# FP4 feed-forward: gate and up from unscaled four-bit codes, with scales applied to partial sums on VectorE

## The reference, cut to the part that the change touches

The last of the four stages is a gated feed-forward with four-bit weights. Each group of 128 inputs of an output has one scale.

## Time and profile before

| What | Before |
|---|---|
| median of three runs | 3637.9 us (3635.45 to 3652.6) |
| profiled execution: its own time, its span | 3638.45 us, 3636.4 us |
| TensorE busy, whole span | 3136.3 us (86%) |
| VectorE busy, whole span | 2145.2 us (59%) |
| ScalarE busy, whole span | 1129.8 us (31%) |
| GpSimd busy, whole span | 920.0 us (25%) |

### The profile page before, as it was taken

One profiled execution on the slowest core, in us unless ns is written; L12 is line 12 of the kernel. 1 busy time (PEld: TensorE's weight loads), 2 busy tenths in 40 slices (PEclk: granted clock), 3 DMA queues, 4 the chain that ended last, 5 costly groups with the idle time before them and its releaser, 6 DMA issues. The chain is left out here.

```text
span 3636.4 us, 70836 instructions
## 1 busy us (share of the span) xinstructions
PE 3136.3 (86%) x28608; PEld 1789.6 (49%) x28608; DVE 2145.2 (59%) x4148; ACT 1129.8 (31%) x2102; POOL 920.0 (25%) x716
## 2 busy tenths in 40 slices
PE   4799999999998637999988888888888589999998
PEld 2577767677677503444434443444344234444443
DVE  4555755756654367888886666676667472333322
ACT  3134232332341144333333334333443232222221
POOL 0111211311211106777762111111111051111111
PEclk9899899999997558999999899999999899999999
DMA  2000110100000042000000000000000140000000
GB/s 87 13 13 2 37 36 3 36 10 29 25 2 25 24 153 90 0 0 0 0 1 21 1 2 1 2 2 2 1 2 1 36 109 13 12 12 12 12 12 24
DMA packets 40880, 78.24 MB, mean 22 GB/s; under 512 B 4104, under 2 KB 8968, under 8 KB 40584
## 3 DMA queue, kind: packets, MB, share of 16 engines
q1 hardware_dynamic: 40584, 74.06, 6.3%
HBM read 57.27 MB, written 16.78 MB: 20 GB/s over the span
## 5 line engine op out<-in xcount | busy, mean ns | idle before, releaser
L2622 DVE SCALAR_TENSOR_TENSOR fp_h<-fp_up,fp_silu 128x512 f32<-128x512 f32 x88 | 60.8, 691 | 395.2 <-PE fp_up L2511 199.6
L2129 ACT ACTIVATE ra_prob<-ra_t 128x512 f32<-128x512 f32 (+3 forms) x512 | 196.7, 438 | 167.1 <-PE ra_t L2008 163.5
L2239 DVE TENSOR_REDUCE ra_mx<-ra_s 128x1 f32<-128x128 f32 x448 | 194.1, 474 | 85.0 <-PE ra_s L1983 81.0
L2580 POOL TENSOR_TENSOR fp_h_lo<-fp_h,fp_h_hi 128x512 f16<-128x512 f32 x88 | 108.3, 1231 | 516.5 <-ACT fp_h_hi L2557 516.5
L1190 DVE SCALAR_TENSOR_TENSOR da_acc<-da_b,da_taps,da_acc 128x511 f32<-128x511 f32 (+2 forms) x216 | 160.3, 744 | 117.7 <-ACT da_acc L909 112.0
L1629 PE MATMUL tf_y<-tf_w,tf_h_hi 128*128 128x512 bf16 x512 | 195.3, 381 | 32.7 <-DVE tf_h_lo L1752 32.5
L1650 PE MATMUL tf_z<-io_xT_hi,tf_w 128*128 128x512 f16 x512 | 195.6, 382 | 9.9 <-PEq L1487 9.9
L1705 POOL TENSOR_TENSOR tf_sq<-tf_h 128x512 f32<-128x512 f32 x120 | 178.6, 1488 | 85.8 <-DVE tf_h L1747 84.6
L1651 PE MATMUL tf_z<-io_xT_lo,tf_w 128*128 128x512 f16 x512 | 195.4, 382 | 0.0
L1630 PE MATMUL tf_y<-tf_w,tf_h_lo 128*128 128x512 bf16 x512 | 194.7, 380 | 0.0
L2509 PE MATMUL fp_gate<-io_xT_hi,fp_w_hi 128*128 128x512 f16 x352 | 135.3, 384 | 45.1 <-POOL fp_w_lo L2433 24.0
(11 more groups left out here) (379 smaller groups left out, 8184.8 us busy)
## 6 DMA issues: line engine op xcount, KB each, us to landing
fp_words<-fp_words SPq DMA_DIRECT2D x33, 256.0 KB
da_x_in<-x SPq DMA_DIRECT2D x8, 1024.0 KB, 5.5
da_x_res<-x SPq DMA_DIRECT2D x8, 1024.0 KB, 5.5
mixed<-da_x_res SPq DMA_DIRECT2D x8, 1024.0 KB, 4.3
io_x<-mixed SPq DMA_DIRECT2D x8, 1024.0 KB, 13.4
out<-io_x SPq DMA_DIRECT2D x8, 1024.0 KB, 4.3
fp_scl<-fp_scales SPq DMA_DIRECT2D x33, 128.0 KB
tq_stage<-W_fc_T SPq DMA_DIRECT2D x16, 256.0 KB, 5.1
```

The source lines that it names most:

```text
L2129: act.activation(wedge(j, e, k), t_ps[step(j, k, e) % RING][:, k * P:T], ACT.Exp, scale=SCORE_SCALE).then_inc(ev["exp_done"].sem, 1)
L2239: dve.reduce_max(mx[:, j % 2, t, e:e + 1], banks[e][:, 0:(t + 1) * P], AX).then_inc(ev["mx_ready"].sem, 1)
```

```diff
-        w_hi, w_lo = s.sb("w_hi", [P, JC, KINDS, W], F16), s.sb("w_lo", [P, JC, KINDS, W], F16)
-
-        words, scl = s.sb("words", [P, LOADS, W], I32), s.sb("scl", [P, LOADS, W], F16)
+        w_gu = s.sb("w_gu", [P, JC, 2, W], F16)
+        w_hi, w_lo = s.sb("w_hi", [P, JC, W], F16), s.sb("w_lo", [P, JC, W], F16)
+        NPART = 2 * KC
+        scl16, gu_scl = s.sb("scl16", [P, JC * NPART], F16), s.sb("gu_scl", [P, JC * NPART], F32)
 ...
+            if m >= 2 and is_down(m - 2):
+                d = (m - 2) // KINDS
+                pool.wait_ge(hi_cut, d + 1)
+                pool.tensor_tensor(w_lo[:, d, :], val[:, d % 2, :], w_hi[:, d, :], ALU.subtract).then_inc(lo_cut, 1)
 ...
+                act.wait_ge(bits_ready, k + 1)
+                act.activation(w_gu[:, d, k % KINDS, :], as_f16(k), ACT.Copy, scale=2.0 ** 14).then_inc(code_cut, 1)
 ...
-            def product(out, j, kind):
-
-                for k in range(KC):
-                    hi, lo = (w[:, j, kind, k * P:(k + 1) * P] for w in (w_hi, w_lo))
-                    pe.matmul(out[:, :], hi, ln.hi[:, k, :], start=(k == 0), stop=False)
-                    pe.matmul(out[:, :], hi, ln.lo[:, k, :], start=False, stop=False)
-                    mm = pe.matmul(out[:, :], lo, ln.hi[:, k, :], start=False, stop=(k == KC - 1))
-                return mm
+            def free(i, n):
+                if n % NPART < 2:
+                    pe.wait_ge(ev["started"].sem, ev["started"].upto(i, 2 * (n // NPART) + n % NPART + 1))
+                else:
+                    pe.wait_ge(ev["folded"].sem, ev["folded"].upto(i, (NPART - 2) * (n // NPART) + n % NPART - 1))
+
+            def partial(i, j, kind, k):
+
+                n = j * NPART + 2 * k + kind
+                if n >= RINGS:
+                    free(i, n - RINGS)
+                out, codes = part_ps[n % RINGS], w_gu[:, j, kind, k * P:(k + 1) * P]
+                pe.matmul(out[:, :], codes, ln.hi[:, k, :], start=True, stop=False)
+                pe.matmul(out[:, :], codes, ln.lo[:, k, :], start=False, stop=True).then_inc(ev["part_ready"].sem, 1)
 ...
+                for j in range(JC):
                     if first:
-                        pe.wait_ge(hi_cut, KINDS * j + kind + 1)
-                        pe.wait_ge(lo_cut, KINDS * j + kind + 1)
-
-                for j in range(JC):
-                    decoded(j, 0)
-                    pe.wait_ge(ev["silu_ready"].sem, ev["silu_ready"].upto(i, j))
-                    product(g_ps, j, 0).then_inc(ev["gate_ready"].sem, 1)
-                    decoded(j, 1)
-                    pe.wait_ge(ev["h_ready"].sem, ev["h_ready"].upto(i, j))
-                    product(u_ps, j, 1).then_inc(ev["up_ready"].sem, 1)
+                        pe.wait_ge(code_cut, 2 * (j + 1))
+                        if j >= 2:
+                            pe.wait_ge(hi_cut, j - 1)
+                            pe.wait_ge(lo_cut, j - 1)
+                    for k in range(KC):
+                        for kind in range(2):
+                            partial(i, j, kind, k)
                     if 1 <= j < JC - 1:
                         down(i, j - 1)
 
-                decoded(JC - 1, 2)
-                if not last:
-                    pe.wait_ge(ev["silu_ready"].sem, ev["silu_ready"].upto(i))
-                    ln.transposes(pe, i + 1, range(0, 2))
+                if first:
+                    pe.wait_ge(hi_cut, JC)
+                    pe.wait_ge(lo_cut, JC)
                 down(i, JC - 2)
                 if not last:
-                    ln.transposes(pe, i + 1, range(2, KC))
+                    pe.wait_ge(ev["folded"].sem, ev["folded"].upto(i))
+                    ln.transposes(pe, i + 1)
                 down(i, JC - 1)
 ...
+            def start(i, j):
+                for kind, acc in enumerate((g_acc, u_acc)):
+                    n = j * NPART + kind
+                    act.wait_ge(ev["part_ready"].sem, ev["part_ready"].upto(i, n + 1))
+                    if j >= 2:
+                        if kind:
+                            act.wait_ge(ev["h_ready"].sem, ev["h_ready"].upto(i, j - 1))
+                        else:
+                            act.wait_ge(ev["silu_ready"].sem, ev["silu_ready"].upto(i, j - 1))
+                    act.activation(acc[:, j % 2, :], part_ps[n % RINGS][:, :], ACT.Copy, scale=gu_scl[:, n:n + 1]).then_inc(ev["started"].sem, 1)
+
             def trip(i, first, last):
                 for j in range(JC):
-                    if first:
-                        decode_between(act, decode_act, j)
-                    act.wait_ge(ev["gate_ready"].sem, ev["gate_ready"].upto(i, j + 1))
+                    if j == 0:
+                        if first:
+                            decode_between(act, decode_act, 0)
+                        start(i, 0)
+                    act.wait_ge(ev["folded"].sem, ev["folded"].upto(i, (NPART - 2) * (j + 1) - 1))
                     if j >= 2:
                         act.wait_ge(ev["h_ready"].sem, ev["h_ready"].upto(i, j - 1))
-                    act.activation(silu[:, j % 2, :], g_ps[:, :], ACT.Silu, scale=1.0 / (XS * FS)).then_inc(ev["silu_ready"].sem, 1)
+                    act.activation(silu[:, j % 2, :], g_acc[:, j % 2, :], ACT.Silu, scale=1.0 / XS).then_inc(ev["silu_ready"].sem, 1)
+                    if j + 1 < JC:
+                        if first:
+                            decode_between(act, decode_act, j + 1)
+                        start(i, j + 1)
                     act.wait_ge(ev["h_ready"].sem, ev["h_ready"].upto(i, j + 1))
 ...
+            def fold(i, j, k, kind):
+                n, acc = j * NPART + 2 * k + kind, (g_acc, u_acc)[kind]
+                dve.wait_ge(ev["part_ready"].sem, ev["part_ready"].upto(i, n + 1))
+                if k == 1:
+                    dve.wait_ge(ev["started"].sem, ev["started"].upto(i, 2 * j + kind + 1))
+                else:
+                    dve.wait_ge(ev["folded"].sem, ev["folded"].upto(i, (NPART - 2) * j + 2 * (k - 2) + kind + 1))
+                dve.scalar_tensor_tensor(out=acc[:, j % 2, :], in0=part_ps[n % RINGS][:, :], scalar=gu_scl[:, n:n + 1], in1=acc[:, j % 2, :],
+                                         op0=ALU.mult, op1=ALU.add).then_inc(ev["folded"].sem, 1)
 ...
+                    between = []
                     for _ in range(1 if j == BEHIND else 2):
                         if behind and j != BEHIND + 1:
-                            behind.pop(0)()
+                            between.append(behind.pop(0))
                     if ahead and j >= AHEAD and j != AHEAD + TT + 1:
-                        ahead.pop(0)()
+                        between.append(ahead.pop(0))
+                    for k in range(1, KC):
+                        for kind in range(2):
+                            fold(i, j, k, kind)
+                        if k < KC - 1 and between:
+                            between.pop(0)()
+                    while between:
+                        between.pop(0)()
                     dve.wait_ge(ev["silu_ready"].sem, ev["silu_ready"].upto(i, j + 1))
-                    dve.wait_ge(ev["up_ready"].sem, ev["up_ready"].upto(i, j + 1))
+                    dve.wait_ge(ev["folded"].sem, ev["folded"].upto(i, (NPART - 2) * (j + 1)))
                     if j >= 2:
                         dve.wait_ge(ev["lo_ready"].sem, ev["lo_ready"].upto(i, j - 1))
-                    dve.scalar_tensor_tensor(out=h[:, j % 2, :], in0=u_ps[:, :], scalar=HS / (XS * FS), in1=silu[:, j % 2, :],
+                    dve.scalar_tensor_tensor(out=h[:, j % 2, :], in0=u_acc[:, j % 2, :], scalar=HS / XS, in1=silu[:, j % 2, :],
                                              op0=ALU.mult, op1=ALU.mult).then_inc(ev["h_ready"].sem, 1)
```

More of the change, by code:

```diff
@@ L2376 @@
 LEAD_TILES = 3
+RINGS = 4
 FS = 2.0 ** 8
@@ L2392, in fp4_ffn @@
         x_stored = s.sem("x_stored")
-        w_hi, w_lo = s.sb("w_hi", [P, JC, KINDS, W], F16), s.sb("w_lo", [P, JC, KINDS, W], F16)
-        words, scl = s.sb("words", [P, LOADS, W], I32), s.sb("scl", [P, LOADS, W], F16)
+        w_gu = s.sb("w_gu", [P, JC, 2, W], F16)
+        w_hi, w_lo = s.sb("w_hi", [P, JC, W], F16), s.sb("w_lo", [P, JC, W], F16)
+        NPART = 2 * KC
+        scl16, gu_scl = s.sb("scl16", [P, JC * NPART], F16), s.sb("gu_scl", [P, JC * NPART], F32)
+        words, scl = s.sb("words", [P, LOADS, W], I32), s.sb("scl", [P, 2, W], F16)
         moved, bits = s.sb("moved", [P, 2, W], I32), s.sb("bits", [P, 2, W], I32)
@@ L2400, in fp4_ffn, with is_down, codes_upto, downs_upto @@
         loaded = [s.sem(f"loaded{k}") for k in range(LOADS)]
+        scl_loaded = [s.sem(f"scl_loaded{k}") for k in range(2)]
         moved_ready, bits_ready, val_ready = s.sem("moved_ready"), s.sem("bits_ready"), s.sem("val_ready")
[L2402 to L2406, removed]
+        code_cut, hi_cut, lo_cut = s.sem("code_cut"), s.sem("w_hi_cut"), s.sem("w_lo_cut")
```

(105 more changed lines are left out.)

## The result

The kernel after the change takes 3581.39 us (median of four runs, 3578.34 to 3589.27), the kernel before 3639.36 us beside it. The ratio is 0.9834, with a 95% interval from 0.9809 to 0.9859: 58 us less. The forecast was 3608 us.

A forecast was written before the change was run, and what follows sets the result against it. The prediction took TensorE's matmul slots to bound the last stage before the change. Its terms, 6 x 6 + 9 - 20, were put at 25 to 30 us saved: 3608 us, range 3570 to 3645.

The forecast's parts named there:

- VectorE takes over: Later trips of the last stage: VectorE's work grows to 73 us a trip, more than TensorE's 68 us.
- about 6.7 us a block: Later trips: each block lasts about 6.7 us, eleven 74 us; with the trip's end 81 us, 6 us saved per middle trip.
- ring of dependences: Each block: down, first partial sums and their copies, high and low part of h, then next down; about 6.7 us.
- four terms: Each block: down 2.6 us, first partial sums with ScalarE's copies 2.1, high part of h 0.630, GpSimd's low part 1.218.
- 13.7 were allowed: Last block and trip's end: 6.7 us for a block, about 7 more for transposes, last down and copies of y.
- 20 us lost: First trip: decode falls by 17 us but VectorE gains 46 us of additions; 126 us against 106.00, 20 us lost.
- block of 11 us: First trip: decode, additions and ScalarE's copies follow each other in every block, about 11 us each, giving 126 us.
- 36 and 9 saved and 20 lost: Whole stage: six middle trips save 6 us each, the last trip 9 us, and the first trip loses 20 us.
- The other side: Last stage: pausing TensorE gets a lower clock, VectorE's gaps grow to 8 us a block; 3660 us, chance of slower 0.17.

## Why the time fell by 58 us, and where the forecast was right and wrong

**The main cause.** TensorE bound the stage (in a later trip before the change it was busy for all of the 87.20 us), and the change takes 88 of 396 product matmuls out of each trip. With a third matmul put back into every partial sum, and everything else of the change kept, a middle trip went from 78.43 to 88.34 us and the kernel to 3656.71 us, slower by a factor of 1.003 (0.9999 to 1.006) than before the change. The 88 matmuls were worth 19 us of TensorE a trip (88 x 0.2155, the distance from one matmul to the next in us); the trip got 8.8 us shorter, from 87.23 to 78.43.

**Where the other 10 us went.** That VectorE takes over was right. Its busy time rose from 27.04 to 69.94 us a trip. The ten blocks ahead of the last take 66.0 us, where TensorE's 28 matmuls a block need 60.3. With two of the six additions of each block left out, the trip fell to 73.76 us: 4.7 us are VectorE's work beyond the next limit, 4.2 of them in those ten blocks. With ScalarE's copies moved behind the high part of h, which only puts a wait of 1.27 us on VectorE in every block, nearly the whole gain went (87.05 us a trip, 3645.61 us). Most of the rest goes to the trip's end: from the first addition of the last block to that of the next trip 12.4 us pass, 6 more than in a block, as the transposes, the last down and ScalarE's copies of y come first.

**The step "about 6.7 us a block", so that a trip saves 6 us: mis-sized, and for half the blocks the wrong mechanism.** The forecast let a ring of dependences (down, the first partial sums, ScalarE's copies, the two parts of h, the next down) set every block. The ring is there, at 6.31 us and not 6.7; this shows where VectorE has little to do, and with two of six additions left out in nine of ten blocks. The forecast's four terms make 6.55 us as they stand; the one that was too large is that of the first partial sums and ScalarE's copies, 2.1 us where the trace has 1.78. Five of ten blocks are longer than the ring, 6.6 to 7.2 us, and these follow VectorE's additions and norm steps. The ten blocks take 66.0 us, 1 us less than 6.7 each, and the last block with the end 12.4 us where 13.7 were allowed. So 78.4 us came out and not 81, and the middle trips saved 52.8 us and not 36.

**The step "20 us lost" in the first trip: wrong.** The first trip took 128.2 us before and 127.6 us after. The forecast compared its 126 us with a stretch of 106 us that began 22 us after the stage's first operation, in the middle of the decode. It gave no terms for its block of 11 us; a block took 9.6 us in the mean, ten of them 95.9 us, with 22.1 us ahead of the first addition and 9.6 us at the end. That 126 lies near the 127.6 measured is luck: eleven blocks of 11 us make 121, so the long blocks stood in for a start that was hardly counted. VectorE did set this trip: with two of six additions a block left out its busy time there fell by 14.5 us (98.18 to 83.71) and the trip by 14.0.

**The sum.** The forecast's terms, 36 and 9 saved and 20 lost, make 25 us; it said 25 to 30 and 3608 us. The first trip was off by 20 us and the six middle trips by 17, both the same way. Code ahead of the stage, which came out 5.8 us longer, took some back, and the time came out 27 us below the forecast. It stayed in the range of 3570 to 3645 us, which was wide enough for both misses.

**The other side did not come.** A lower clock for a TensorE that pauses in every block was the way to a slower kernel. TensorE's weight loads do wait for banks and for the low part of h in most blocks, up to 0.7 us at a time and 1.1 to 1.6 us around a trip's start, and the granted clock was 1.00 in the later trips. In the whole first trip it was 0.82 (0.89 before). There TensorE was not the limit: only ahead of the last block did VectorE wait for a partial sum (1.41 us), and two blocks in a row took the same time, one at a clock of 0.82 and one at 1.00 (start and end, length, busy time and records of TensorE, its weight loads, VectorE, ScalarE and GpSimd, clock, DMA share, GB/s):

```profile
2920.32:2929.96 9.64, 7.90 (x29) 3.01 (x30) 8.30 (x15) 4.08 (x8) 2.27 (x2) 0.82 0.39 96
2929.96:2939.59 9.63, 6.62 (x29) 2.41 (x30) 8.30 (x15) 4.08 (x8) 2.28 (x2) 1.00 0.40 99
```

**VectorE and GpSimd.** Some of VectorE's steps take two to three times as long when GpSimd is at work. In the kernel before, the masking of the codes took 1.38 us when it started inside one of GpSimd's subtractions, mostly that for the low part of h, and 0.42 us when it did not:

```profile
2942.91 1.38 DVE L2465 TENSOR_SCALAR fp_bits<-fp_moved 128x512 int32<-128x512 int32 x1
...
2946.62 0.42 DVE L2465 TENSOR_SCALAR fp_bits<-fp_moved 128x512 int32<-128x512 int32 x1
```

```profile
2942.71 1.30 POOL L2580 TENSOR_TENSOR fp_h_lo<-fp_h,fp_h_hi 128x512 f16<-128x512 f32 x1 [0.77 <-ACT fp_h_hi L2557]
```

The Trainium skill, in "SBUF — State Buffer", section "Who interferes with whom", says that VectorE and GpSimd share one pair of SBUF ports, that a VectorE instruction with two SBUF inputs or in a two-port mode contends for it, and that one with at most one SBUF input outside those modes does not. The traces agree: in the first trip h, with both inputs in SBUF, went from a mean of 0.692 to 1.008 us when 22 subtractions that nobody reads were added to GpSimd's work, while the additions, with one input in PSUM, stayed at 0.74 us.

## What to carry to other kernels

A group scale moved behind the product saves the low part of the weights, but each partial sum then costs a pass over PSUM: here 19 us of TensorE were bought with 43 us of VectorE, and it paid because VectorE had been idle for 60 of 87 us. Before counting such a gain, add up the engine that receives the work block by block, norm steps included, and put every copy that its next block waits for ahead of work that only a later engine needs. When a stretch of a trace is taken as the length of a stage, begin it at the stage's first operation, and not where the span was cut.

## What the runs showed that was not expected

- With pauses of TensorE in every block the granted clock stayed at 1.00, in a trip of 78.4 us in which 308 matmuls and 16 transposes fill about 68 us. With ScalarE's copies behind the high part of h, where a weight load of TensorE waits up to 2.3 us for a bank, it was 0.96 to 1.00 in the middle trips.
- The order of two operations on ScalarE, which is busy for 30.39 of 78.40 us, is worth 8.6 us a trip. Moving the copies back also took 2.9 us off VectorE's busy time: three kinds of its norm steps then ran at 0.54 to 0.73 us in the mean and not at 0.76 to 0.96, as with the change, where half of them start beside GpSimd's subtraction.
- ScalarE's copy from PSUM with a scale per partition takes 0.68 us, that of y with none 0.60 us. The Trainium skill, in "ScalarE: Activation LUTs", section "What ACT_TABLE_LOAD costs", puts each operand of one value per partition at about 93 ns; the trace is near that, with about 80.
